# A softmax division between two halves of a product, fewer and shorter band stores, and score strips ordered by half

## What was changed

Six edits. `OWN_AT` lists the steps of the last tile in which the first half's sets are weighed and summed: the sum of set 4 and the weighing of set 5 go from step 29 to step 30, the sum of set 5 from 30 to 31. Step 28 of the last tile becomes a full step. Strip `DUOS * h + a` takes the place of `SIDES * a + h`, so each half has 64 neighbouring partitions; `from_other_half` needs two copies of 64 partitions. An ordinary stage is stored in four transfers of 64 rows, the open stage in eight of 24 (its own 48 rows, without the 16 that belong to the final stage). `late_pick` follows the new places. And the division of the open stage moves from step 125 into step 126, between the two halves of that step's product.

```diff
+OWN_AT = (24, 25, 26, 27, 28, 30, 31)
-           (1, 12, 17, 25, 31))
+           (1, 12, 17, 25, 28, 31))
...
-        bands_per_stage = 16 * 2 * SIDES * DUOS
-        bands_before_last = bands_per_stage * FINAL_STAGE
+        bands_per_stage = 16 * 2 * SIDES
+        bands_before_last = bands_per_stage * OPEN_STAGE + 16 * 2 * SIDES * DUOS
...
             for store in (store_main, store_turned_around):
-                for a in range(DUOS):
-                    for h in range(SIDES):
-                        at = 32 * (SIDES * a + h)
-                        store(queue, REGION_ROWS * r + 32 * a, attn[at:at + 32, r, :], h, 32, band_stored)
+                for h in range(SIDES):
+                    if stage == OPEN_STAGE:
+                        n = PAIR_ROWS * (LATE_M - REGION)
+                        for a in range(DUOS):
+                            at = REGION_ROWS * h + 32 * a
+                            store(queue, REGION_ROWS * r + 32 * a, attn[at:at + n, r, :], h, n, band_stored)
+                    else:
+                        store(queue, REGION_ROWS * r, attn[REGION_ROWS * h:REGION_ROWS * (h + 1), r, :], h, REGION_ROWS,
+                              band_stored)
...
-                sp.wait_ge(band_stored, bands_per_stage * (stage + 1))
+                sp.wait_ge(band_stored, bands_before_last if stage == OPEN_STAGE else bands_per_stage * (stage + 1))
...
-                                mm = pe.matmul(strip(s_ps[:, r, 0:HALF], SIDES * a + h), diag[:, m % REGION, a, p, :],
+                                mm = pe.matmul(strip(s_ps[:, r, 0:HALF], DUOS * h + a), diag[:, m % REGION, a, p, :],
...
-                            mm = pe.matmul(strip(s_ps[:, r, 0:HALF], SIDES * a + h), diag[:, m % REGION, a, 0, :],
+                            mm = pe.matmul(strip(s_ps[:, r, 0:HALF], DUOS * h + a), diag[:, m % REGION, a, 0, :],
...
-            def product(n):
+            def product(n, halves=range(SIDES)):
...
-                for h in range(SIDES):
+                for h in halves:
...
-                for c in range(STRIPS):
-                    o = STRIP * (c ^ 1)
-                    dve.tensor_copy(to[STRIP * c:STRIP * c + STRIP, 0:1], of[o:o + STRIP, 0:1]).then_inc(done, 1)
+                for h in range(SIDES):
+                    at, o = REGION_ROWS * h, REGION_ROWS * (1 - h)
+                    dve.tensor_copy(to[at:at + REGION_ROWS, 0:1], of[o:o + REGION_ROWS, 0:1]).then_inc(done, 1)
...
-                product(n)
+                if n - 2 in STAGE_END and STAGE_END[n - 2] == OPEN_STAGE:
+                    product(n, (0,))
+                    normalise(OPEN_STAGE)
+                    product(n, (1,))
+                else:
+                    product(n)
                 if n - 1 in STAGE_END and STAGE_END[n - 1] == OPEN_STAGE:
                     row_max(OPEN_STAGE)
                 if not FULL[n - 1]:
                     add_parts(n - 1)
-                if n - 1 in STAGE_END and STAGE_END[n - 1] == OPEN_STAGE:
-                    normalise(OPEN_STAGE)
...
-                if t == LAST and L_POOL_AT + LAG < s <= L_POOL_AT + LAG + len(L_SETS):
-                    sum_own_set(s - LAG - L_POOL_AT - 1)
-                if t == LAST and L_POOL_AT + LAG <= s < L_POOL_AT + LAG + len(L_SETS):
-                    weigh_own_set(s - LAG - L_POOL_AT)
+                if t == LAST and s in OWN_AT:
+                    own = OWN_AT.index(s)
+                    if own > 0:
+                        sum_own_set(own - 1)
+                    if own < len(L_SETS):
+                        weigh_own_set(own)
```

More of the change, by code:

```diff
@@ L1045, in row_max @@
                 from_other_half(other_max, own_max, other_max_ready)
-                dve.wait_ge(other_max_ready, STRIPS * (stage + 1))
+                dve.wait_ge(other_max_ready, SIDES * (stage + 1))
                 dve.tensor_tensor(neg_max[:, 0:1], own_max[:, 0:1], other_max[:, 0:1], ALU.min).then_inc(max_ready, 1)
@@ L1053, in normalise @@
                 from_other_half(other_sum, own_sum, other_sum_ready)
-                dve.wait_ge(other_sum_ready, STRIPS * (stage + 1))
+                dve.wait_ge(other_sum_ready, SIDES * (stage + 1))
                 dve.tensor_tensor(exp_sum[:, 0:1], own_sum[:, 0:1], other_sum[:, 0:1], ALU.add).then_inc(sum_ready, 1)
@@ L1061, in normalise @@
                                       flat(ident[:, :], PAIR_ROWS * (LATE_M - REGION),
-                                           [[P, P], [32, SIDES], [32 * SIDES, DUOS], [1, PAIR_ROWS * (STEPS - LATE_M)]]),
+                                           [[P, P], [REGION_ROWS, SIDES], [32, DUOS], [1, PAIR_ROWS * (STEPS - LATE_M)]]),
                                       inv_sum[:, 0:1], SCALE, ALU.mult, ALU.mult).then_inc(late_pick_ready, 1)
```

## What the kernel has to compute

```
inner = x[:, row] * x[:, col]                       # 528 pairs x 128
fm = relu(inner @ attn_W.T + attn_b)                # 528 x 128
scores = sum(gnn_feature * fm)                      # 528 a row
attn = softmax(scores)
attn_output = (attn @ inner) * 100
h = relu([gnn, attn_output, gnn] @ W_top1 + b_top1)
y = relu(h @ W_top2 + b_top2) @ W_top3
```

## Where the time went without the edit

| | |
|---|---|
| median of three runs | 608.61 us |
| the profiled execution | 609.33 us |
| its span | 607.5 us |
| TensorE matmuls busy | 591.5 us (97%) |
| VectorE busy | 567.9 us (93%) |
| ScalarE busy | 504.0 us (83%) |
| GpSimd busy | 235.6 us (39%) |
| granted TensorE clock, mean | 0.997 |

### One profiled run, no edit

How to read it: one execution, slowest core, us unless ns; L and a number is a source line. 1 busy time by engine, 2 the same in 40 slices (tenths; PEclk the granted TensorE clock), 3 DMA queues, 4 the chain that set the end, 5 groups by cost and what they waited for, 6 DMA issues and landing times.

```text
span 607.5 us, 24776 instructions
## 1 busy us (share of the span) xinstructions
PE 591.5 (97%) x10754; PEld 401.6 (66%) x10754; DVE 567.9 (93%) x793; ACT 504.0 (83%) x1068; POOL 235.6 (39%) x215
## 2 busy tenths in 40 slices
PE   7999999999989999999999999999899999999887
PEld 5555555556669899555567789655467777556456
DVE  5699999999989999999999999999999999999963
ACT  2889899889988878889999878898899878887841
POOL 6688878864323333444423333443100122021010
PEclk9999999999999999999999999999999999999999
DMA  3212311151341113100071111200030011510250
GB/s 96 55 40 93 92 33 41 37 29 21 22 30 22 38 30 30 15 21 15 20 29 26 35 35 30 20 19 2 3 12 13 14 19 18 12 19 14 10 25 8
DMA packets 70189, 17.36 MB, mean 29 GB/s; under 512 B 66289, under 2 KB 67329, under 8 KB 70082
## 3 DMA queue, kind: packets, MB, share of 16 engines
q1 hardware_dynamic: 63634, 6.53, 13.9%
q0 software_dynamic: 4256, 8.68, 6.5%
q10 hardware_dynamic: 2192, 0.57, 0.5%
HBM read 13.84 MB, written 1.92 MB: 26 GB/s over the span
## 4 chain that ended last, share of the span: by engine, by line
PE 80%; DVE 10%; issue 3%; DMA 3%; ACT 2%; POOL 1%; SPq 1%; DVEq 0%; ACTq 0%
PE x_ps L578 63%; PE s_ps L606 7%; DVE inner L903 4%; PE m_ps L658 4%; DVE fm L916 4%; ACT rel L836 2%; PE s_ps L599 2%; PE m_ps L650 1%; DMA band_scratch<-attn 1%; PE s_ps L734 1%; PE x_ps L734 1%; DVE attn_out L1006 1%; POOL rows L473 1%; DMA idx_in<-in_ids 0%; DVE pooled L999 0%
## 5 line engine op out<-in xcount | busy, mean ns | idle before, releaser
L836 ACT ACTIVATE rel<-x_ps,shift,size 128x264 f32<-128x264 f32 x1024 | 489.1, 587 | 73.2 <-PE x_ps L578 60.1
L578 PE MATMUL x_ps<-inner,attn_w_t 128*32 128x264 f32 x8192 | 486.6, 387 | 7.4 <-DVE inner L903 5.4
L578 PEld LDWEIGHTS x_ps<-inner,attn_w_t 128*32 128x32 f32 x8192 | 299.1, 110 | 160.0 <-DVE inner L903 11.7
L903 DVE TENSOR_TENSOR inner<-e_t 128x1056 f32<-128x1056 f32 x256 | 314.0, 1266 | 0.7 <-PE x_ps L578 0.5
L473 POOL DMA_INDIRECT rows<-in_table,idx x128 | 163.0, 1273 | 194.3 <-PE s_ps L606 158.8
L916 DVE SCALAR_TENSOR_TENSOR fm<-rel,turn_sign 128x528 f32<-128x528 f32 x228 | 172.2, 783 | 14.9 <-ACT rel L836 11.3
L501 POOL TENSOR_TENSOR band<-band 128x192 f32<-128x192 f32 (+2 forms) x39 | 32.0, 820 | 114.5 <-DMA band<-band_scratch 114.0
L606 PE MATMUL s_ps<-fm,diag 128*32 128x264 f32 x912 | 75.7, 386 | 0.0
L606 PEld LDWEIGHTS s_ps<-fm,diag 128*32 128x32 f32 x912 | 34.9, 110 | 16.2
L658 PE MATMUL m_ps<-band,rows 128*32 128x132 f32 x896 | 35.5, 276 | 0.0
L658 PEld LDWEIGHTS m_ps<-band,rows 128*32 128x32 f32 x896 | 31.1, 109 | 3.6
(11 more groups left out here) (86 smaller groups left out, 128.7 us busy)
## 6 DMA issues: line engine op xcount, KB each, us to landing
band<-band_scratch SPq DMA_DIRECT2D x128, 18.4 KB, 1.8
rows<-in_table,idx POOLq DMA_INDIRECT x128, 3.0
band_scratch<-attn SPq DMA_DIRECT2D x32, 32.0 KB
band_scratch<-rows SPq DMA_DIRECT2D x1, 784.0 KB, 3.5
w<-in_W_top ACTq DMA_DIRECT2D x2, 256.0 KB, 3.8
w<-in_W_top SPq DMA_DIRECT2D x1, 512.0 KB
band_scratch<-attn SPq DMA_DIRECT2D x32, 1.0 KB
band<-band_scratch SPq DMA_DIRECT2D x24, 12.2 KB, 1.9
```

Of the source, the lines that this page charges most:

```text
L578: mm = pe.matmul(strip(x_ps[:, 2 * a + p, 0:HALF], c), strip_of(attn_w_t, 2 * p + c % 2), inner[:, slot, h, PAIR_ROWS * a + c // 2, :], st ...
L836: act.activation(rel[:, n % 2, a, p, h, :], x_ps[:, 2 * a + p, 0:HALF], ACT.Relu, bias=shift[:, p, c:c + 1], scale=size[:, p, c:c + 1]).th ...
L903: dve.tensor_tensor(inner[:, n % 2, h, :, :].rearrange("p q (i k) -> p q i k", k=HALF_HOPS), flat(e, at, [[P * WIDE, P], [WIDE, QUADS], [1 ...
```

## Forecast, written ahead of the run

TensorE was taken to bound the kernel, with VectorE sometimes late and two paths ending together. 2.7 us in the loop and 2.5 at the end made 5.2, giving 603.4 us, range 601.8 to 606.4.

## Measured

New time over old: 0.9905, so faster.

The changed kernel took 602.25 us (median of 6 runs, 601.0 to 603.2), the kernel before 608.49 beside it; the ratio is 0.9905 (95%: 0.9882 to 0.9927), that is 4.4 to 7.2 us less. The forecast was 603.4 in a range of 601.8 to 606.4. The profiled execution took 603.23 us with a span of 601.3, which is 6.2 under the span of before.

A forecast was written before the change was run, and what follows sets the result against it.

The forecast's parts named there:

- Two copies for four: At each VectorE maximum and division: 0.35 us saved, shortening TensorE's stops in the loop by 2.7 us in all.
- nothing in the loop: Rival: VectorE's lead vanishes in its own pauses, so the copies save no loop time; 606.1 or 607.7 us, chance 0.13.
- the stops at 116 and 117: TensorE's waits at these loop steps share 0.70 us of savings, with about 0.3 us left.
- list of seven stops: TensorE's waits of 0.19 to 0.43 us at steps 18, 34, 53, 66, 85, 116 and 117.
- Step 126: Near the end: its pair products start 1.81 us earlier, through full step 124, the division between product halves, and moved pooling.
- The stores: The open stage's eight stores of 24 rows take 9.0 us instead of 11.5.
- store keeps its length: Rival: each DMA engine's own pieces set the open stage's store time, so it stays 11.5 us; 605.0 us, chance 0.31.
- picture of 12 engines: In the open stage's stores: 24-row transfers run on 12 engines with 2 rows each, as many as 32 rows give 16.
- The line through pieces in all: For the open stage's store: time interpolated between 1280 pieces at 4.1 us and 5120 at 11.5, giving 9.0 for 3840.
- The final stage: At the end: its maximum and division lose 0.35 us each, 0.70 together, between scores and pick.
- The strips: In all scores: order 0, 2, 1, 3 instead of 0, 1, 2, 3 changes nothing.
- slower rival: Rival: strips in the new order run in pairs, 0.45 us for each of 143 groups, up to 668 us; chance 0.06.

The follow-up runs named there:

- e1: The changed kernel with four copies of 32 partitions again in place of two of 64; 604.87 us, ratio 0.9970 to the kernel before.
- e6: The kernel before with only the new end schedule (full step 124, split division, moved pooling sets), old strips, copies and stores; 607.29 us, ratio 0.9981.
- e3: The changed kernel with the open stage's division whole, back in step 125, ahead of step 126's undivided product; 601.18 us, ratio 0.9894.
- e5: The kernel before with the new strips, two copies and new stores, but its own schedule at the end; 603.19 us, ratio 0.9914.
- e7: The changed kernel with step 124 halved again, its add_parts back on VectorE; 601.54 us, ratio 0.9882.
- e2: The changed kernel with the open stage's eight stores of 32 rows in place of 24; 602.53 us, ratio 0.9932.
- e9: The changed kernel run again, unedited; 602.42 us, ratio 0.9893.
- e4: The changed kernel with the scores' strips in ascending order 0, 1, 2, 3 in place of 0, 2, 1, 3; 601.14 us, ratio 0.9902.
- e8: The changed kernel with GpSimd's memset of the open stage's bands delayed until after step 98's scores; 599.82 us, ratio 0.9862.
- e10: The changed kernel with GpSimd's memset delayed until after step 98's scores, run once more; 599.67 us, ratio 0.9859.

## Review

### Why the prediction was right

Its direction and its main steps held; by medians it was 1 us short of the gain (6.2 against 5.2), within the interval of 4.4 to 7.2.

- **Two copies for four.** Forecast 0.35 us at each maximum and division, 2.7 in the loop. Measured 0.68 - 0.33 = 0.35 us each. The kernels with two copies differ from those with four (before, e1, e6) by about 0.5 in 18-36 (without e3, and with 0.2 that e1 doesn't show), 0.5 in 38-60, 0.8 in 64-90 and 0.9 in 95-125, with 0.35 at step 18: 3.0. The rival "nothing in the loop" is refuted by e1 and e5. Of the stops at 116 and 117 the forecast was right that 0.3 is left: 116's is gone and 117's stands whole. Its list of seven stops missed the one at step 94, 1.59 us of the 5.4 in the earlier trace rows; the change left it as it was, so the sum didn't suffer.
- **Step 126.** Forecast 1.81; from step 125's first pair product to step 126's it took 569.63 - 565.04 = 4.59 us where it was 6.42. e5 (stop back, 9.75), e7 (9.42) and e3 (8.99) against 8.59 show that each part of the schedule has a share. The shares can't be added: of 125-127 the layout alone takes 0.71 us (e5), the schedule alone 1.71 (e6), both 1.87.
- **The stores.** Forecast 9.0 us, bounds 9.0 and 11.5; measured 8.3 to 9.2, and the rival "store keeps its length" is refuted by e2, though its picture of 12 engines was right. The line through pieces in all was the right one. What came behind it was longer than forecast: from first load to pooling 582.94 - 577.17 = 5.77 us instead of 4.75, with the last landing 1.0 us longer.
- **The final stage.** Forecast 0.70; from step 127 to the pick it took 582.26 - 573.63 = 8.63 us where it was 9.32, so 0.69. But the stretch behind step 127 lost 1.28. The other 0.6 wasn't forecast, and it needed both paths. Pooling waited less for the fold (0.68 us behind the pick, where it was 1.08), and the late pooling came 0.18 sooner after it. From late store to late load it took 586.90 - 583.35 = 3.55 us where it was 4.1. The prediction kept both as they were. They aren't steady: e9, the same kernel, has 3.70 us between late store and late load and lost 0.94 behind step 127. There the fold ran early, across the division (`late_pick` 0.54 us, where 0.24 is usual), and TensorE then stood 0.24 us for the late loads:
```profile
580.62 0.54 DVE L1066 TENSOR_SCALAR late_pick<-ident,inv_sum 128x32 f32<-128x32 f32 x1
...
588.95 0.43 PE L707 MATMUL s_ps<-rows 128*32 128x132 f32 x8 [0.24 <-DMA rows<-band_scratch]
```

Such a stop, 0.17 to 0.60 us, stands in seven of the twelve experiments, all with stores of 24 rows: with these it is mostly the late path that ends last.

- **The strips.** Forecast nothing, slower rival 0.06; e4 shows nothing.
- **What the sum left out.** 0.8 in the first stretch, of which 0.35 is step 18's stop and the rest within that stretch's own wander; 0.56 in 36-38, which wanders as much, and -0.81 at step 64, the long gather. That these nearly cancel in the profiled execution is luck; that the sum agrees with the time is borne out step by step above, as far as an interval of 4.4 to 7.2 us can say.

What the forecast got least right is the weight of its parts: it gave the schedule 1.81 of its 5.2 us, and e5 shows that 4.8 to 5.2 us come without it, since the layout alone takes step 126's stop from 2.07 to 1.39 us and the end still gains.

### What to carry to other kernels

Where a second engine is only just late, small instructions count in full: find the stops of the bottleneck, add what the engine ahead of them saves since its last pause, and cap it by the stop. At an end with two paths, work out both before crediting either: shortening one alone lost 0.6 of its 1.7 us again here. List all stops before a change and read those that are left after it: the largest of them (a memset on an engine with time to spare) cost 1.7 us by the traces, where the new schedule alone brought 1.1 (e6, from step 125 to the end).

### What the runs showed of the hardware that was not expected

- GpSimd's memset of 2.7 us held VectorE's tensor_scalars of 0.4 us for 2.1 and 2.2 us. The Trainium skill, "SBUF — State Buffer", section "SBUF: two separate sides", says that the two engines share one pair of ports, which an instruction holds to its end; the end of the long signs 0.1 and 0.2 us behind the memset's agrees. Across a tensor_tensor product the same memset held nothing (e8, e10).
- While GpSimd folded, one instruction of VectorE's final division could take longer: the 128 x 1 add 0.54 and 0.42 us (e3, e5) in place of 0.16, `late_pick` 0.42 to 0.60 (e4, e7, e9) in place of 0.24. Not each overlap did so: 0.26 in e8.
- A copy between partitions takes 0.146 us (median) for 32 of them and 0.148 for 64.
- Transfers of tiny pieces to DRAM took a time that follows the pieces in all, 8.3 to 9.2 us for 3840 and 10.5 to 11.5 for 5120, though the semaphores show 12 engines for the first and 16 for the second.
